# Layer-norm variances in column tiles, reciprocal deviations stored to DRAM as rows and spread back

**Trace summary.** One profiled execution on the slowest core, in us unless ns is written; L12 is line 12 of the kernel. 1 busy time (PEld: TensorE's weight loads), 2 busy tenths in 40 slices (PEclk: granted clock), 3 DMA queues, 4 the chain that ended last, 5 costly groups with the idle time before them and its releaser, 6 DMA issues.

```text
span 3080.2 us, 133553 instructions
## 1 busy us (share of the span) xinstructions
PE 2695.5 (88%) x56874; PEld 1872.1 (61%) x56874; DVE 1940.2 (63%) x3440; ACT 2004.8 (65%) x4241; POOL 487.5 (16%) x624
## 2 busy tenths in 40 slices
PE   0089999999999788999999999999999999999986
PEld 0077777777777545665755756646657557466463
DVE  4578888888888724546556456465465564654655
ACT  0077777777777646657667577576576675775764
POOL 4022222222222200011011010010110110100102
PEclk9999999999999999999999999999999999999998
DMA  9822222222222110011010010010110100100001
GB/s 160 155 63 65 64 64 64 65 64 64 64 65 64 44 28 17 9 27 32 3 33 19 16 33 13 23 33 6 30 30 6 34 17 18 33 13 23 22 7 29
DMA packets 146423, 124.80 MB, mean 41 GB/s; under 512 B 106064, under 2 KB 139856, under 8 KB 144336
## 3 DMA queue, kind: packets, MB, share of 16 engines
q1 hardware_dynamic: 137648, 97.95, 14.8%
q0 software_dynamic: 8192, 19.28, 1.9%
q10 hardware_dynamic: 288, 3.24, 0.3%
HBM read 81.86 MB, written 38.54 MB: 39 GB/s over the span
## 4 chain that ended last, share of the span: by engine, by line
PE 39%; ACT 16%; DVE 6%; issue 4%; DVEq 0%; ACTq 0%; POOLq 0%; POOL 0%
PE bank L1003 39%; ACT var_rstd L876 3%; ACT gate_t L895 2%; ACT gate_u L899 2%; ACT gate_t L897 2%; ACT squares L868 2%; ACT gate_u L906 1%; ACT ffn_y L924 1%; DVE ffn_y L1267 1%; ACT mixer_out L916 1%; DVE ffn_hidden L1270 1%; DVE gate_t L1228 1%; ACT mixer_in L975 1%; ACT var_rstd L879 1%; DVE gate_u L1231 1%
## 5 line engine op out<-in xcount | busy, mean ns | idle before, releaser
L843 POOL TENSOR_TENSOR out_chunk<-tokens_tail,ffn_o 128x448 f32<-128x448 f32 x112 | 117.8, 1052 | 1766.8 <-DVE ffn_o L1275 1766.8
L653 DVE TENSOR_REDUCE max<-bank 113x16 f32<-113x784 f32 x256 | 248.3, 970 | 65.1 <-PE bank L567 65.1
L656 DVE TENSOR_TENSOR shifted<-bank,max 113x784 f32<-113x784 f32 x256 | 250.0, 976 | 32.8 <-DVE max L653 0.2
L1003 PE MATMUL bank<-xmid_chunk,weights 64*128 64x448 f32 (+1 forms) x672 | 230.8, 602 | 43.0 <-ACT ffn_o L929 17.3
L1003 PEld LDWEIGHTS bank<-forward_twiddles,dft 128*96 128x96 f32 x1600 | 198.9, 168 | 107.0 <-issue 58.1
L489 ACT ACTIVATE probsT<-bank 113x392 f32<-113x392 f32 x512 | 228.3, 506 | 54.4 <-PE bank L583 54.4
L1226 DVE SCALAR_TENSOR_TENSOR gate_u<-bank,minus_rd,gate_t 96x256 f32<-96x256 f32 (+1 forms) x208 | 97.6, 469 | 253.5 <-ACT gate_u L899 248.0
L1003 PE MATMUL bank<-forward_twiddles,dft 128*96 128x128 f32 x1600 | 220.9, 282 | 22.6 <-DVE gate_t L1228 13.6
L567 PE MATMUL bank<-k,q 64*49 64x98 f32 x8192 | 202.6, 247 | 27.1 <-issue 26.3
L868 ACT ACTIVATE squares<-bank 128x448 f32<-128x448 f32 x224 | 121.4, 542 | 158.6 <-PE bank L1003 158.6
L567 PEld LDWEIGHTS bank<-k,q 64*49 64x49 f32 x8192 | 180.0, 121 | 68.3 <-issue 68.3
(11 more groups left out here) (127 smaller groups left out, 5821.4 us busy)
## 6 DMA issues: line engine op xcount, KB each, us to landing
x_stats_in<-x_dram SPq DMA_DIRECT2D x32, 588.0 KB, 25.4
x_group<-x_dram SPq DMA_DIRECT2D x256, 73.5 KB, 2.6
x_residual<-x_dram SPq DMA_DIRECT2D x256, 73.5 KB, 1.9
x_mid<-x_mid_group POOLq DMA_DIRECT2D x256, 73.5 KB, 2.1
xmid_chunk<-x_mid SPq DMA_DIRECT2D x224, 84.0 KB, 2.1
out_dram<-out_chunk SPq DMA_DIRECT2D x224, 84.0 KB, 1.9
forward_twiddles<-twiddles_dram ACTq DMA_DIRECT2D x1, 1600.0 KB, 6.7
inverse_twiddles<-twiddles_dram ACTq DMA_DIRECT2D x1, 1568.0 KB, 10.7
```

Of the source, the lines that this page charges most:

```text
L653: nc.vector.tensor_reduce(top, src, AX.X, ALU.max).then_inc(mxs.sem, 1)
L656: nc.vector.tensor_tensor(p[PROW, b, :, :, :, 0:WT].rearrange("p r w s t -> p r (w s) t"), src, top.unsqueeze(3).to_broadcast([64 + WT, 2, ...
L843: nc.gpsimd.tensor_tensor(ob[:, k % 2, :], xb[:, tok], o16[:, k % 2, :], ALU.add)\
L1003: return nc.tensor.matmul(dst, lhs, rhs, start=start, stop=stop)
```

**Starting point.**

- three runs, us: 3073.85, 3075.95, 3077.71 (median 3075.95)
- profiled execution, its time and its span, us: 3082.14, 3080.2
- mean granted clock of TensorE: 0.985
- TensorE busy over the span: 2695.5 us (88%)
- ScalarE busy over the span: 2004.8 us (65%)
- VectorE busy over the span: 1940.2 us (63%)
- a round, 1508 to 1629 us: TensorE, ScalarE, VectorE busy: 112.97, 80.91, 68.00 us
- its stretch of norm F, 1508 to 1530 us: 20.34, 20.75, 15.22 us
- its stretch of norm A, 1576 to 1599 us: 21.58, 12.69, 11.70 us

**Task.**

```python
def _ln_t(v, eps=1e-05):
    m = jnp.mean(v, axis=-1, keepdims=True)
    s = jnp.var(v, axis=-1, keepdims=True)
    return (v - m) / jnp.sqrt(s + eps)
...
    x = _L0_conv_ref(x, ...)           # attention, MLP
    t = _to_tokens(x)                  # (32, 3136, 48)
    t = t + _L1_attn_ref(_ln_t(t), ...)   # layer norm "A": w1, relu, fft over tokens, gate, ifft, w2
    t = t + _L1_ffn_ref(_ln_t(t), ...)    # layer norm "F": 48 -> 192 -> 48 in 8-bit floats
    return _from_tokens(t, x)
```

**Patch.** The seven chunks of each norm become three sets: (0, 1), (2, 3, 4) and (5, 6). The variance of each chunk of a set is a product with a matrix of 32 columns, of which two are used (one for each image), at columns 0, 32 and 64 of one bank. ScalarE takes Ln and Exp once for a set, over up to 96 partitions. The SyncE queue stores the two rows of each chunk to DRAM, waits, and loads them into the 48 channels of each image, into the buffer that held the squares; VectorE waits for that load. PSUM banks and the order of the stretches around the norms are dealt out anew.

```diff
-LAG = 2
+LN_G = {"F": [(0, 1), (2, 3, 4), (5, 6)], "A": [(0, 1), (2, 3, 4), (5, 6)]}
...
+SV = 5
...
+P3 = [[("t", 5), ("c", 0), ("c", 1)], [("t", 6), ("c", 2), ("v", 0), ("c", 3)], [("z", 0), ("c", 4), ("v", 1)],
+      [("z", 1), ("c", 5)], [("z", 2), ("c", 6), ("v", 2)], [("z", 3)], [("z", 4)], [("z", 5)]]
+P3_DVE = [("z", 0), ("n", 0), ("n", 1), ("z", 1), ("z", 2), ("n", 2), ("n", 3), ("n", 4), ("z", 3), ("z", 4), ("z", 5),
+          ("n", 5), ("n", 6)]
...
+                for g, chunks in enumerate(LN_G[ln]):
+                    for n in chunks:
+                        side.append(("xc" + ln, n, ln_s[ln], n, stream, n % 5))
+                    side.append(("var" + ln, g, ve_s[ln], g, stream, 5))
...
-            side += [("fup", j, y16_s, j, "tail", (3, 0, 5)[j]) for j in range(HB)]
+            side += [("fup", j, y16_s, j, "tail", (5, 2, 3)[j]) for j in range(HB)]
...
+                def spread(ln, i):
+                    for g, chunks in enumerate(LN_G[ln]):
+                        if len(chunks) > 1:
+                            sp.wait_ge(rs_s[ln].sem, rs_s[ln].done(i, g))
+                            for at in range(len(chunks)):
+                                sp.dma_start(rs_dram[g % 2, at], rs[32 * at:32 * at + 2, g % 2, :]).then_inc(row_s, 16)
+                                stored[0] += 16
+                            sp.wait_ge(row_s, stored[0])
+                            first = chunks[0] % SV
+                            for b in range(2):
+                                sp.dma_start(sv[64 * b:64 * b + C, first:first + len(chunks), :],
+                                             rs_dram[g % 2, 0:len(chunks), b, :].unsqueeze(0)
+                                             .to_broadcast([C, len(chunks), CH])).then_inc(bc_s[g % 2], 16)
...
-                    mm(bank_of["var" + ln, n][:, 0:CH], c("avg"), sq[:, n % (LAG + 1), :]).then_inc(vr_ps[ln].sem, 1)
+                    for at, k in enumerate(LN_G[ln][n]):
+                        ins = mm(bank_of["var" + ln, n][32 * at:32 * at + 32, 0:CH], c("avgrow"), sv[:, k % SV, :]) \
+                            if len(LN_G[ln][n]) > 1 else \
...
-                        if t is not None and n >= LAG:
-                            variance("F", t, n - LAG)
+                        if t is not None and n in (2, 5, 7):
+                            variance("F", t, (2, 5, 7).index(n))
...
-                        if t is not None and n >= LAG:
-                            layernorm("F", t, n - LAG)
+                        for k in {4: (0, 1), 7: (2, 3, 4)}.get(n, ()) if t is not None else ():
+                            layernorm("F", t, k)
...
+                        if t is not None and n == 1:
+                            layernorm("F", t, 5)
+                            layernorm("F", t, 6)
...
+        put("avgrow", rows, b, np.full((C, 1), 1.0 / C))
```

More of the change, by code:

```diff
@@ L62 @@
 A_D = len(A_T) - 4
-LAG = 2
+LN_G = {"F": [(0, 1), (2, 3, 4), (5, 6)], "A": [(0, 1), (2, 3, 4), (5, 6)]}
+UNIT_OF = {ln: {n: g for g, chunks in enumerate(units) for n in chunks} for ln, units in LN_G.items()}
+SPREADS = {ln: [sum(len(chunks) > 1 for chunks in units[e::2]) for e in range(2)] for ln, units in LN_G.items()}
+SV = 5
 T_LAST = {n: min(2 * n + 1, NX - 1) for n in range(NT)}
@@ L66 @@
 T_LATE = [n for n in range(NT) if T_LAST[n] + 3 >= NX]
-BESIDE_LN = [[("t", n) for n in T_LATE[:1]], [("t", n) for n in T_LATE[1:]]] + [[("z", n)] for n in range(NZ)] + [[]]
+P3 = [[("t", 5), ("c", 0), ("c", 1)], [("t", 6), ("c", 2), ("v", 0), ("c", 3)], [("z", 0), ("c", 4), ("v", 1)],
+      [("z", 1), ("c", 5)], [("z", 2), ("c", 6), ("v", 2)], [("z", 3)], [("z", 4)], [("z", 5)]]
+P3_DVE = [("z", 0), ("n", 0), ("n", 1), ("z", 1), ("z", 2), ("n", 2), ("n", 3), ("n", 4), ("z", 3), ("z", 4), ("z", 5),
+          ("n", 5), ("n", 6)]
 W_COLS = dict(wq=64, wk=64, wv=96, wp=64, w1=256, w2=192, proj_b=1, g1=1, b1=1, g2=1, b2=1, mlp_b2=1, rd=1, idg=1, rb=1, ib=1,
@@ L72 @@
 P_COLS = dict(wa1=192, wa2=C, fw1=128 * HB, fw2=128 * HB, a1g=MH, a1b=MH, a1m=MH, a1v=MH, a2g=C, a2v=C)
-C_COLS = dict(cen=128, avg=128, pair=128, ident=128, ones=32, qmask=2, kmask=2, f1=2 * NQ, i1=2 * NJ,
+C_COLS = dict(cen=128, avg=128, avgrow=32, pair=128, ident=128, ones=32, qmask=2, kmask=2, f1=2 * NQ, i1=2 * NJ,
               padone=1, lneps=1)
@@ L105, in build @@
     ALU, ACT, AX = mybir.AluOpType, mybir.ActivationFunctionType, mybir.AxisListType
+    rs_dram = nc.dram_tensor("rstd_bounce", [2, 3, 2, CH], f32, kind="Internal").ap()
     xm_dram = nc.dram_tensor("x_mid", [B, C, N], f32, kind="Internal").ap()
@@ L263, in build @@
         sq_s = {ln: step(f"squares_ready{ln}", NCH, 1) for ln in "AF"}
-        vr_ps = {ln: step(f"variance_product{ln}", NCH, 1) for ln in "AF"}
-        ve_s = {ln: step(f"variance_ready{ln}", NCH, 1) for ln in "AF"}
-        rs_s = {ln: step(f"rstd_ready{ln}", NCH, 1) for ln in "AF"}
+        vr_ps = {ln: step(f"variance_product{ln}", len(LN_G[ln]), 1) for ln in "AF"}
+        ve_s = {ln: step(f"variance_ready{ln}", len(LN_G[ln]), 1) for ln in "AF"}
+        rs_s = {ln: step(f"rstd_ready{ln}", len(LN_G[ln]), 1) for ln in "AF"}
+        row_s = sem("rstd_rows_stored")
+        bc_s = [sem(f"rstd_spread{e}") for e in range(2)]
         ln_s = {ln: step(f"layernorm_ready{ln}", NCH, 1) for ln in "AF"}
@@ L731, in build @@
             hid = sb("mlp_hidden", [128, 2, HB, CH], at=part)
-            sq = sb("squares", [128, LAG + 1, CH], at=part)
-            ve = sb("var_rstd", [128, 2, CH], at=part)
+            sv = sb("squares_rstd", [128, SV, CH], at=part)
+            rs = sb("rstd_rows", [96, 2, CH], at=part)
             ln = sb("mixer_tokens", [128, NJ, NA], at=part)
@@ L753, in layernorm_tiles, with last_norm, spread_done @@
             def layernorm_tiles(ln, stream):
[L754 to L758, removed]
+                for g, chunks in enumerate(LN_G[ln]):
+                    for n in chunks:
+                        side.append(("xc" + ln, n, ln_s[ln], n, stream, n % 5))
+                    side.append(("var" + ln, g, ve_s[ln], g, stream, 5))
+            def last_norm(ln, i):
+                if ln == "F":
+                    return ("A", i + 1) if i + 1 < PAIRS else ("F", i - 1)
+                return ("F", i - 2) if i > 1 else ("A", i - 1 if i else None)
+            def spread_done(ln, i, g):
+                lots = {"A": (i, max(i - 1, 0)), "F": (min(i + 2, PAIRS), i)}[ln]
+                return 32 * (lots[0] * SPREADS["A"][g % 2] + lots[1] * SPREADS["F"][g % 2] + g // 2 + 1)
             side = []
             layernorm_tiles("F", "tail")
-            side += [("fup", j, y16_s, j, "tail", (3, 0, 5)[j]) for j in range(HB)]
+            side += [("fup", j, y16_s, j, "tail", (5, 2, 3)[j]) for j in range(HB)]
             mlp = []
@@ L771, in build @@
                     mlp += [("down", n - 2, x1_s, n - 2, "front")]
-            side += [tile + ((4, 1, 2, 3, 0, 5)[n % 6],) for n, tile in enumerate(mlp)]
+            side += [tile + ((4, 5, 2, 3, 0, 1)[n % 6],) for n, tile in enumerate(mlp)]
             layernorm_tiles("A", "front")
@@ L780, in build @@
                 mid += [("t", n, t_s, n) for n in T_AFTER[m]]
-            for tiles in BESIDE_LN:
-                mid += [(kind, m, t_s if kind == "t" else z_s, m) for kind, m in tiles]
+            for kind, m in [tile for tiles in P3 for tile in tiles if tile[0] in "tz"]:
+                mid += [(kind, m, t_s if kind == "t" else z_s, m)]
             mid = [tile + ("mid", n % 2) for n, tile in enumerate(mid)]
@@ L817, in store @@
                             .then_inc(out_st[k % 2], 16)
+                stored = [0]
+                def spread(ln, i):
[11 more added lines that the diff above has]
+                                             .to_broadcast([C, len(chunks), CH])).then_inc(bc_s[g % 2], 16)
                 def body(f, m, t):
@@ L822, in body @@
                             load(f, k)
+                    if t is not None:
+                        spread("F", t)
                     for k in range(NCH):
@@ L827, in body @@
                             load(f, k + XR)
+                    if f is not None:
+                        spread("A", f)
                 sp.wait_ge(s_init3, 1)
@@ L867, in square, with rstd @@
                     act.wait_ge(xc_ps[ln].sem, xc_ps[ln].done(i, n))
[L868 to L876, removed]
+                    if n >= SV:
+                        act.wait_ge(ln_s[ln].sem, ln_s[ln].done(i, n - SV))
+                    else:
+                        other, rnd = last_norm(ln, i)
+                        if rnd is not None:
+                            act.wait_ge(ln_s[other].sem, ln_s[other].done(rnd))
+                    nc.scalar.activation(sv[:, n % SV, :], bank_of["xc" + ln, n][:, 0:CH], ACT.Square,
+                                         bias=c("padone")).then_inc(sq_s[ln].sem, 1)
+                def rstd(ln, i, g):
+                    chunks = LN_G[ln][g]
```

(54 more changed lines are left out.)

**Estimate beforehand.** TensorE was taken to set nearly all the pace, with the DRAM trip on the path: 3.3 us plus 1.8 us lost, some 5 us a round, about 75 us over 16 rounds, giving 3145 us (8 in 10 between 3045 and 3220).

**After the run.** Run time went up by 9.3%.

The changed kernel takes 3360.52 us (median of four runs, 3359.12 to 3370.99) beside 3076.83 us of the kernel before (median of four, 3073.85 to 3079.54): a ratio of 1.093, 95% interval 1.0905 to 1.0954. That is 284 us slower, outside the forecast range and four times the forecast loss.

What follows compares the result with a forecast made beforehand.

Steps and rivals of the forecast that it cites:

- The variance products shrink, by about 6.7 us a round: TensorE, both norms: fourteen variance products a round become six sets on separate, overlapping columns, so about 6.7 us can go.
- A trip is 5 to 6 us: Each set's rows to DRAM and back: store, load and the waits between take 5 to 6 us, six times a round.
- The second set is ready 20.9 us into the round: Feed-forward norm: second set ready about 1528.8, rows land about 1534.5, three up products end about 1536, 3.3 us later.
- Nothing further behind the up products: Feed-forward network into the MLP: the sum counted 3.3 us at the up products and no further delay behind them.
- The mixer norm loses 1.8 us: Mixer norm: last trip lands about 1599, so the mixer's first product comes at about 1601 instead of 1599.07, 1.8 us later.
- All products at the durations of the kernel before: TensorE, whole round: the sum used durations from the kernel before and had no term for a lower clock.
- The strongest other way: Trip near 4 us or delay absorbed afterwards: most of 6.7 us stays saved, about 3010 us; faster by over 0.2% given 0.23.

**Why the prediction was wrong.**

It forecast the right direction and a quarter of the size: 5 us more a round and 3145 us, where a round took 19.2 us more (121.0 to 140.2) and the kernel 3360.52. Of a round's loss 13.7 us stand ahead of the first MLP product, where 3.3 were forecast, 3.6 in the mixer norm's stretch, where 1.8 were, and 1.9 in the mixer's products, where none were.

The main cause is the trip of the deviations through DRAM, in the chain of waits ahead of the feed-forward network's up products and twice more in the mixer norm's stretch. With norms that multiply by a constant and no longer wait for the trip, and as many bytes still moved, the kernel took 3152.39 us, 208 of the 284 us less; at most about 35 of these come from the constant, which is quicker to multiply by. The second cause is the new place of the feed-forward norms in VectorE's program. With them moved earlier as well the kernel took 3023.58 us, 45 us less than the kernel before on the same chip (3068.83); with the norms moved alone it still took 3263.51. The half clock behind the waits is part of both.

- **The variance products shrink, by about 6.7 us a round: nearly right.** Three of them, on separate columns of one bank, take 0.95 us where the granted clock was 1.00, as do two; two in a row took 1.67 before, 0.84 each. Six sets are 5.7 us against 11.8, which is 6.1 us less. The Trainium skill has this in "TensorEngine Tiling (Array Packing)", When to Use Tiling: a left operand of 32 columns lets four products share the array. The trace agrees for three, of 32-bit numbers.
- **A trip is 5 to 6 us: nearly right.** It took 5.0 and 5.5 us for two chunks and 6.7 for three, from the end of Exp to the norm: for three, 0.6 us of issues and gaps, 1.2 for the store, 0.3 for the next issue, 4.4 for the load. The store and the load stand one behind the other, and the store does not shrink in step with its bytes: stores of 84 KB landed in 1.9 us, one of 3.5 KB took 1.2 from the end of its issue. The Trainium skill describes a fixed part of about 2 us beside the bytes in "DMA: Bandwidth & Descriptors", Anatomy of one DMA, for GpSimd's queue. This store, on SyncE's queue, took less than that.
- **The second set is ready 20.9 us into the round: this step failed first.** It was ready after 24.2 (1704.48 less 1680.25). Ahead of it the sixth centred product waits 4.00 us, because VectorE has the norms of chunks 0 and 1 behind the sixth gate. The sum had followed the load and not VectorE's program from one line to the next. The first chunk's three up products, which wait for two norms behind the trip, ended 32.8 us into the round, and 22.7 in the kernel before: 10.0 us later and not 3.3. Part of that gap is a misreading: the products that ended just before 1532.7 were those of the second chunk, while the first chunk's had ended at 1530.67.
- **Nothing further behind the up products: wrong.** The first MLP product waited another 2.88 us, as it needs the bank of chunk 5, whose norm stands behind the next gate. The new table of banks and the moved norms were in the diff; the sum had no term for them. Moving the feed-forward norms, those of chunks 0 and 1 ahead of the sixth gate and those of chunks 5 and 6 ahead of the next, was worth 97 us with the trip and 129 us without.
- **The mixer norm loses 1.8 us: half of it.** Its stretch grew by 3.6 us, from 23.27 to 26.88. The wait ahead of the sixth centred product was there, as forecast, and took 1.9 us. But TensorE's idle time grew from 1.5 to 5.6 us in all: it also waits for squares (0.72 us twice) and for copies of the inverse transform that stand behind the norms on VectorE (0.89 and 0.79 us).
- **All products at the durations of the kernel before: wrong, and missing as a term.** Before, the stretches of the round ran at a granted clock of 1.00, which is 2.4 GHz; after, at 0.87 to 0.94, with 0.50 (1.2 GHz) right behind a wait of 3.75 us, from 1711 to 1716 us. Eight products of the transform took 1.11 us ahead of a 4.00 us wait and 1.91 behind it. TensorE's busy time rose by 6.1 us a round though its work fell by about as much. With spare products put into the waits the kernel took 3272.53 us, 88 us less for more work. The Trainium skill describes this in "TensorE: Matmul & The Clock Gate", HAM oscillation: a wait for a DMA between bursts of products lets the clock fall, and the next burst starts at the low one. The traces here agree, with 0.50 behind the wait for the load.

Two smaller slips change little. The sum itself was added loosely: 16 rounds of 5 us are 80 and not 75, and 3145 is 69 above the kernel before. And the wait of 0.81 us in the kernel before ends with ScalarE's logarithm, which frees the bank, and not with the deviation.

The strongest other way, a trip of 4 us or a later stretch that absorbs the delay, did not happen: from the first MLP product to the end of its stretch it is 43.1 us as before, so the delay ahead of it stays.

What stays open: why the kernel without either wait gains 45 us at most and not the 98 that 16 rounds of 6.1 us would give. The trace shows waits of a set for its last squares (0.72 us) and of the inverse transform for its last copy (0.78 us), and products at the lower clock behind such waits: its norm F stretch took 23.1 us at 0.93, where the kernel before took 21.7 at 1.00. Which of them sets the end was not tried.

**What to carry to other kernels.**

A value that goes out to DRAM and back costs two transfers in a row, 5 to 7 us here, whatever it saves on the engines. From these runs one would expect it to pay only where each consumer has that much other work ahead of it, on every engine in whose program it stands; no run here shows such a case. Price a wait of TensorE at more than its length: the half clock on what followed was at least 88 of 284 us here. And where a norm, a copy or any other release of a bank is moved in an engine's program, follow the program line by line to what now stands ahead of it.

**What the runs showed of the hardware.**

- TensorE with 13 spare products of about 0.8 us in a round's waits made the kernel 88 us faster than with the waits empty. Behind filled waits the granted clock was 1.00, behind a wait of 2.45 us left empty in the same round 0.67.
- Three 128 x 32 products into columns 0, 32 and 64 of one bank took 0.95 us, against 0.92 us for one of 128 x 128 by itself and 1.67 us for two in a row.
- Loads in pairs, each of which gives rows of one image to 48 partitions, landed in 3.0 us with 168 KB each (two rows) and 4.2 us with 252 KB each (three rows).
- VectorE's product of the mixer norm, which writes in transposed order, took 0.677 us with a constant as second operand and 0.984 us with a buffer read in transposed order.
